# Register loads of TensorE split and moved, and multiplications by zeros added in three places of a fused decoder kernel

## The diff under test

- The reads of `seg_i` (32 positions and 5 experts) leave step 30. The experts and the first 16 positions are read behind the loop, ahead of the last output product; the other 16 positions behind the fifth segment.
- 10 products of an identity matrix with zeros, 512 columns each, stand in step 27 (step 3 of the last batch, counted from 0) ahead of the output product. Behind the loop 12 more stand ahead of the last batch's counts, and 6 ahead of its permutation.
- Of the 17 segments that ran ahead of the windows, 11 instead of 14 now run ahead of the counts, 12 instead of 16 ahead of the permutation, and one more behind it. The first 16 window positions are read in four groups of four, with one segment ahead of each.

```diff
--- before.py
+++ after.py
@@ -38,6 +38,8 @@
 LATE_LO = {0: 5, 1: 6, 2: 7, 3: 8, 4: 9}
 XN_UNIT = 2048.0
 LAST = B - 1
+FIRST_LOADED = 5
+IDLE_PRODUCTS = 10
 WIN = 64
 PARTS_LAST = S // WIN
 RING = 22
@@ -45,7 +47,7 @@
 AT_LOGITS, AT_COUNTS, AT_TABLES, AT_COLUMNS = 3, 4, 5, 6
 SUMS = 3
 STAGED_AT = {"product": 2, "x1": 5, "exp": 9, "std": 13, "logits": 17, "perm": 17}
-MULTIPLIED_AT = {"product": 2, "rows": 8, "logits": 9, "counts": 14, "perm": 16, "starts": 17}
+MULTIPLIED_AT = {"product": 2, "rows": 8, "logits": 9, "counts": 11, "perm": 12}
 
 
 def program(nc, x, ctxT, smask, kmask, wq, wk, wv, wo, xw, ffw, ffscale, masks, tables, consts, causal, out, scratch):
@@ -1260,6 +1262,11 @@
                         transposes(xnrow, proj[:, bank(6, "K"), :]).then_inc(xnT_in_bank, 1)
                     if not (first and l == 0):
                         transpose_probs(v - 1, (l - 1) % 2)
+                    if last and l == AT_LOGITS:
+                        pe.wait_ge(proj_read_by_act, use(b, 4, "K") - 1)
+                        pe.wait_ge(proj_read_by_dve, dve_seen(use(b, 4, "K"), b, 4, "K"))
+                        for _ in range(IDLE_PRODUCTS):
+                            mm(proj[:, bank(4, "K"), :], id_bf[:, :], zeros_bf[:, :], start=True, stop=True)
                     if not (first and l < 2):
                         if first and l % 2 == 0:
                             pe.wait_ge(w_lo_ready, SLICES.index(f"O{(l - 2) // 2}") + 1)
@@ -1286,9 +1293,6 @@
                         router_sums()
                     if last and l == AT_COLUMNS:
                         sort_columns()
-                        pe.wait_ge(tl["tables"], 1)
-                        out_at.extend(load_seg(mybir.EngineType.PE, 0, 0, E_N, SUMS * 512 + (NA - 1) * H))
-                        extra_e.extend(load_seg(mybir.EngineType.PE, 2, 0, EXTRA, E_N - 1))
                     if last and l == 7:
                         for m in range(NA // 2):
                             transpose_sorted(m)
@@ -1358,11 +1362,15 @@
                 t_.then_inc(tl["transposed"], 1)
 
             out_at, extra_e = [], []
+            pe.wait_ge(tl["zeros"], 1)
             batches(pe, body)
             V = B * STEPS
             transpose_probs(V - 1, 1)
             output(V - 2, 6)
             weigh(V - 1, NG - 1)
+            pe.wait_ge(tl["tables"], 1)
+            extra_e.extend(load_seg(mybir.EngineType.PE, 2, 0, EXTRA, E_N - 1))
+            out_at.extend(load_seg(mybir.EngineType.PE, 0, 0, E_N // 2, SUMS * 512 + (NA - 1) * H))
             output(V - 1, 7)
             pe.wait_ge(tl["zeros"], 1)
             pe.wait_ge(tl["sortedT"], 2)
@@ -1387,6 +1395,13 @@
                 while done[0] < min(upto, SEGS):
                     multiply(done[0])
                     done[0] += 1
+
+            multiplies(FIRST_LOADED)
+            out_at.extend(load_seg(mybir.EngineType.PE, 0, E_N // 2, E_N, SUMS * 512 + (NA - 1) * H))
+            def idle_products(n):
+
+                for _ in range(n):
+                    mm(banks[:, out_bank[0], :], id_bf[:, :], zeros_bf[:, :], start=True, stop=True)
 
             multiplies(MULTIPLIED_AT["rows"])
             pe.wait_ge(x2_ready, B)
@@ -1398,11 +1413,14 @@
             pe.wait_ge(x1_ready, B)
             token_logits(y_flat)
             multiplies(MULTIPLIED_AT["counts"])
+            pe.wait_ge(tl["sortedT"], NA // 2)
+            idle_products(12)
             pe.wait_ge(lb["onehot"], 1)
             pe.wait_ge(logits_read, B + 1)
             mm(ot[:, 0:TT * E_N], tri_bf[:, 1], last_oh[:, :], start=True, stop=True).then_inc(lb["counts"], 1)
             mm(y_flat[:, 0:TT * E_N], tri_bf[:, 0], last_oh[:, :], start=True, stop=True).then_inc(lb["counts"], 1)
             multiplies(MULTIPLIED_AT["perm"])
+            idle_products(6)
             pe.wait_ge(lb["perm"], TT)
             pe.wait_ge(lb["rows_lo"], 1)
             pe.wait_ge(tl["sortedT"], NA // 2)
@@ -1420,9 +1438,12 @@
                     last_i[0:1, a:b], engines=[mybir.EngineType.PE], min_val=0, max_val=top,
                     skip_runtime_bounds_check_because="a start is below the rows' number, and an expert ends ahead of a bound below it")[1]
 
+            multiplies(done[0] + 1)
             edges = load_last(E_N, E_N + PARTS_LAST - 1, E_N - 1)
-            starts = list(load_last(0, 16, 8 * P - 2 * WIN))
-            multiplies(MULTIPLIED_AT["starts"])
+            starts = []
+            for a in range(0, 16, 4):
+                multiplies(done[0] + 1)
+                starts = starts + list(load_last(a, a + 4, 8 * P - 2 * WIN))
             pe.wait_ge(lb["x_copied"], 1)
             pe.wait_ge(lb["x_added"], 1)
 
```

## The computation

```python
x = x + attn(layernorm(x), wq, wk, wv, wo)          # 16 heads, 4 KV heads, block top-k
x = x + xattn(ctx, ctx, mask, kmask, layernorm(x), Wq, bq, Wk, bk)
# expert layer, on layernorm(x)
logits = jnp.einsum('bsd,ed->bse', x, router_w)
probs = softmax(logits); top1_w = max(probs); top1_idx = argmax(probs)
w_scaled = jnp.clip(jnp.round(weight / 0.5), -1, 1) * scale[:, None]
for e_idx, mask_e in enumerate(expert_masks):        # 32 experts
    y = jnp.einsum('bsi,oi->bso', x, w_scaled * mask_e)
    out = jnp.where((top1_idx == e_idx)[..., None], y * top1_w[..., None], out)
```

## Baseline

| what | value |
|---|---|
| runs | 344.11 us median of 3 (340.42 to 345.27) |
| profiled execution | 342.43 us, span of the trace 340.5 us |
| busy share of the span | TensorE 89%, VectorE 69%, ScalarE 67%, GpSimd 56% |
| granted TensorE clock, 0 to 240 us | 1.00 |
| 240 to 262 us | 0.84 (TensorE busy 18.99 of 22.00 us) |
| 262 to 310 us | 1.00 |
| 302 to 310 us | TensorE busy 2.70 of 8.00 us, VectorE 7.36 |
| 310 to 314 us | 0.63 (TensorE busy 4.00 of 4.00 us) |
| 314 to 318 us | 0.94 |
| 280 to 283 us, 283 to 287 us | VectorE busy 1.54 of 3.00 and 4.00 of 4.00 us |

### One profiled run, no edit

One profiled execution on the slowest core, in us unless ns is written; L12 is line 12 of the kernel. 1 busy time (PEld: TensorE's weight loads), 2 busy tenths in 40 slices (PEclk: granted clock), 3 DMA queues, 4 the chain that ended last, 5 costly groups with the idle time before them and its releaser, 6 DMA issues.

```text
span 340.5 us, 7238 instructions
## 1 busy us (share of the span) xinstructions
PE 301.6 (89%) x2191; PEld 263.6 (77%) x2192; DVE 233.7 (69%) x877; ACT 226.8 (67%) x618; POOL 189.1 (56%) x197
## 2 busy tenths in 40 slices
PE   7898899999999989999998999999599986567991
PEld 3566798888889979898988889888599876445970
DVE  3577667856557778748667875758959839999062
ACT  2778899797867887886888698967568665120000
POOL 6476575776647766545687557453635890112053
PEclk9999999999999999999999999999789999997996
DMA  8995014336000000000000000000000130002011
GB/s 242 359 394 100 2 32 93 58 69 126 0 2 0 3 1 2 1 0 0 0 0 0 0 0 2 0 3 2 0 2 35 63 96 0 3 0 65 3 63 62
DMA packets 6253, 16.02 MB, mean 47 GB/s; under 512 B 784, under 2 KB 3024, under 8 KB 6224
## 3 DMA queue, kind: packets, MB, share of 16 engines
q0 software_dynamic: 2192, 7.28, 9.1%
q1 hardware_dynamic: 3728, 7.90, 6.6%
q10 hardware_dynamic: 304, 0.49, 0.6%
HBM read 17.73 MB, written 2.13 MB: 58 GB/s over the span
## 4 chain that ended last, share of the span: by engine, by line
PE 53%; DVE 17%; ACT 14%; issue 10%; DMA 2%; POOL 1%; DVEq 1%; SPq 0%; ACTq 0%
PE banks L1158 9%; PE wide L1193 9%; PE banks L1175 6%; ACT pp L503 4%; PE wide L1204 4%; PE wide L1194 4%; PE banks L1164 3%; PE banks L1173 3%; PE banks L1379 3%; PE banks L1184 3%; ACT qs L459 3%; DMA experts<-in_wq_dram 2%; ACT oT_hi L452 2%; PE banks L1151 2%; PE banks L1434 2%
## 5 line engine op out<-in xcount | busy, mean ns | idle before, releaser
L328 POOL TENSOR_TENSOR qs<-qs,tab_sb 128x512 f32<-128x512 f32 (+1 forms) x48 | 53.9, 1124 | 43.4 <-ACT qs L459 43.4
L1193 PE MATMUL wide<-pp,values 128*128 128x256 f32 x128 | 41.4, 406 | 7.0 <-ACT pp L503 5.6
L331 POOL TENSOR_TENSOR qs<-qs 128x512 f32<-128x512 f32 x32 | 41.6, 1300 | 10.4 <-DVE qs L595 6.5
L458 ACT ACTIVATE qs<-banks 64x512 f32<-64x512 f32 (+1 forms) x48 | 25.2, 524 | 28.0 <-PE banks L1158 25.0
L1175 PE MATMUL banks<-kt,qs 128*128 128x264 f32 x128 | 42.5, 414 | 0.0
L1204 PE MATMUL wide<-w_hi,oT_hi 128*128 128x256 f32 x128 | 38.9, 304 | 4.0 <-DVE oT_lo L595 4.0
L390 POOL TENSOR_TENSOR experts<-experts,tern_h 128x512 f16<-128x512 f16 (+1 forms) x32 | 38.8, 1215 | 1.8 <-DVE tern_h L707 1.8
L1204 PE MATMUL wide<-w_lo,oT_hi 128*128 128x256 f32 x128 | 36.1, 282 | 0.0
L1204 PE MATMUL wide<-w_hi,oT_lo 128*128 128x256 f32 x128 | 36.0, 281 | 0.0
L595 DVE TENSOR_TENSOR oT_lo<-wide,oT_hi 128x512 fp32r<-128x512 f32 x32 | 22.1, 691 | 15.6 <-ACT oT_hi L452 15.5
L529 ACT ACTIVATE pp<-pp,small 128x256 f32<-128x256 f32 x64 | 32.2, 503 | 0.0
(11 more groups left out here) (244 smaller groups left out, 871.8 us busy)
## 6 DMA issues: line engine op xcount, KB each, us to landing
experts<-in_masks_dram POOLq DMA_DIRECT2D x8, 512.0 KB, 6.6
experts<-in_wq_dram SPq DMA_DIRECT2D x4, 512.0 KB, 13.7
xscore<-scratch_rows SPq DMA_DIRECT2D x4, 264.0 KB, 3.3
experts<-in_wo_dram SPq DMA_DIRECT2D x2, 512.0 KB, 13.3
spill<-in_wo_dram SPq DMA_DIRECT2D x2, 512.0 KB, 12.5
rows<-in_x_dram SPq DMA_DIRECT2D x1, 768.0 KB, 14.5
experts<-in_wk_dram SPq DMA_DIRECT2D x1, 512.0 KB, 4.5
tab_sb<-in_tables_dram SPq DMA_DIRECT2D x1, 512.0 KB, 8.8
```

The source lines that it names most:

```text
L328: nc.gpsimd.tensor_tensor(sw, sw, (sin_sb if width == 1 else sinq_sb)[:, :].unsqueeze(1).to_broadcast([P, width, S]), ALU.mult).then_inc(s ...
L331: nc.gpsimd.tensor_tensor(dst, dst, sw, ALU.add).then_inc(rotation_done, 1)
L1193: mm(ot[:, h * S:(h + 1) * S], values[:, 0, g * D:(g + 1) * D], pT[:, h, 0:S], start=True, stop=False)
```

## Expected

The last quarter's end was taken as set by TensorE's queue, VectorE's staging and TensorE's granted clock. Gains of 1.6 + 1.1 + 1.5 + 0.3 = 4.5 us take 344.1 to 339.6 us, range 335.5 to 343.5 us.

## Measured

The kernel now needs 0.84% less time.

| | before | changed |
|---|---|---|
| median of 20 runs each | 341.96 us | 338.25 us |
| lowest, highest | 338.67, 345.27 us | 337.68, 341.27 us |
| mean | 341.50 us | 338.84 us |
| ratio of the runs, 95% interval | | 0.9916 [0.9893, 0.9939] |

By the ratio the kernel became faster by 0.84%, 2.9 us of 342 us; the medians lie 3.7 us apart and the means 2.7 us. The three runs that stood ahead of the prediction had a median 2.15 us above that of the 20. Of the changed kernel's 20 runs, 15 lie between 337.68 and 338.43 us and four between 340.59 and 341.27 us. The traced execution is one of the four (341.17 us, span 339.4 us), so its rows show both what the change gives and what it costs in such a run.

A forecast was written before the change was run, and what follows sets the result against it.

The forecast's parts named there:

- Step 27: Last batch: ten zero products fill TensorE's 2.49 us gap ahead of the output product and hold the clock; gain 1.6 us.
- Step 30: Moving 37 register loads (1.64 us) behind the loop gains 1.1 us, as GpSimd's sorted rows may take back part.
- Reading window positions between kept segments: Behind the loop: reading positions between segments gives perhaps 0.3 us more.
- Full clock in the windows: Behind the loop: eighteen zero products and kept-back segments fill idle time around the counts; some 3 us at half clock return 1.5 us.
- The way to a slower end: Behind the loop: zero products overrun their operands, or 12 at half clock delay the counts about 2.5 us; 348 us.

## Looking back

### Why the prediction was right, and where its sum was off

The prediction gave 339.6 us, 1.3% less than 344.1 us, in a range of 335.5 to 343.5 us. Measured were 338.25 us and 0.84% less. Direction and range held; the gain of 4.5 us was too large by half against the 2.9 us of the ratio, and two terms were wrong. The time came out below the 339.6 us although the gain was smaller, because the 344.1 us that the sum starts from, a median of three, was 2.15 us above the median of 20.

The largest single part of the gain is that 37 register loads of TensorE no longer stand ahead of the scores of step 31: that step took 5.96 us instead of 7.83 us. The rest is a clock that no longer falls in two places where TensorE sets the pace, step 27 (1.38 us) and the windows (1.47 us), less 0.82 us that the new order behind the loop costs. With the step 27 products and the moved loads alone, the kernel's ratio was 0.9938 [0.9905, 0.9971], against 0.9916 [0.9893, 0.9939] for the whole change; the intervals overlap, so the times do not show what the rest of the change adds. Each of the two alone could not be told from no change (1.0015 and 0.9983, both intervals with 1 in them), and the new order alone was not run. So the parts rest on distances in traces, one execution of each kernel, and only kernels with the moved loads and at least one more part were faster beyond the noise.

- **Step 27, predicted 1.6 us: right in an execution whose clock would have fallen there.** The argument was that ten zero products fill a gap of 2.49 us and hold the clock, and that part of the gain ends in a wait for VectorE's rows. Between two marks, VectorE's operations that split the results of step 27 and of step 28 into high and low parts, it took 8.02 us before and 6.64 us after, 1.38 us less, and the wait for VectorE's rows grew from 0.31 to 1.59 us. In the five traces of kernels with the products it took 6.64 to 6.66 us, in the three of kernels without them 8.01 to 8.36 us. The half speed ended earlier than the 250.7 us that the prediction read: the granted clock was 0.50 up to 249 us and 1.00 from 250 us on. What the prediction left out is that the clock can fall again later: with these products alone the step gained, and the windows of the last batch then took 21.71 us instead of 20.87 us. That keeping the first fall away brought on the later ones is not shown; with only these products taken out of the changed kernel, the clock fell in step 27 and at 293 us too.
- **Step 30, predicted 1.1 us: the term was too small.** It took 0.5 us off the 1.64 us of loads, as GpSimd's sorted rows might hold step 31 back. They did not hold the path: between VectorE's splits ahead of the scores of step 31 and behind them it took 5.96 us instead of 7.83 us, 1.87 us less, and 5.95 or 5.96 us in every trace with the loads moved. TensorE did wait 0.30 and 0.42 us for GpSimd's rows in the changed kernel, but where it had waited 1.20 us for ScalarE before. From there to VectorE's one-hot rows, the operand of the last batch's counts, it is 22.23 us in both kernels, so VectorE handed the whole lead on and nothing was given back. The loads cost nothing in their new places, which are waits of TensorE for VectorE (1.50 us ahead of the last output product and 2.84 us behind the fifth segment, in the kernel before 1.50 and 2.87 us).
- **Reading window positions between kept segments, predicted 0.3 us of gain: wrong, it costs 0.82 us.** The step said that segments hide the loads. They do in part, but four more segments of 0.44 us now stand between the last row of the table of positions and the first window, where before they ran in idle time ahead of the permutation. The first window comes 3.58 us after the table instead of 2.76 us. With the step 27 products and the moved loads kept and all behind the loop in the old order, it was 2.75 us again.
- **Full clock in the windows, predicted 1.5 us: the size was right, half of its reason was not.** The reason was that 18 zero products and the kept-back segments fill TensorE's idle time around the counts. The windows took 19.40 us instead of 20.87 us, 1.47 us less. With the old order and no zero products they took 20.86 us. But it is not the zero products that do it: without them the windows took 19.26 us, and the mean time stayed at 338.84 us. What remains is the order, in which alone those two kernels differ. In the 8 us ahead of the first window TensorE was busy for 2.70 us before and for 6.31 us after, and in the four traces with the new order the windows took 19.26 to 19.61 us, in the four with the old order 20.86 to 21.71 us. Whether the kept segments or the loads in small groups do it was not tried apart.
- **The way to a slower end, that 12 products at half clock delay the counts by about 2.5 us: the delay came in some executions, the slower end did not.** The prediction put such an end at 348 us. Traced, the products took over 4 us at half clock, VectorE waited 2.95 us for the counts, and the execution took 341.17 us; at full clock they took 2.54 us, VectorE did not wait, and it took 338.47 us. Four of 20 executions lie between 340.59 and 341.27 us. They lie 2.8 us above the median on average and so cost the mean some 0.55 us; without them its gain of 341.50 - 338.84 = 2.66 us would be about 3.2 us. The pair of traces without the delay differs by more, 3.8 us, also because the traced execution of the kernel before (342.43 us) lay 0.9 us above its mean.

In those traces the parts add up: 1.38 + 1.87 - 0.82 + 1.47 = 3.90 us, against 3.8 us between the spans. That the predicted 4.5 us came near it is in part luck: the loads were put 0.77 us too low and the reading of positions 1.12 us too high. The timing adds what the traces cannot say: the best execution moved only from 338.67 to 337.68 us, which fits the 1.87 - 0.82 = 1.05 us of the two parts that do not hang on the clock. The rest comes from executions that lose less to the clock. How often the clock falls at each place was not counted, so this last split is an inference from the times.

The Trainium skill, page "TensorE: Matmul & The Clock Gate", section "Part 1: The HAM clock gate", says that the clock takes two levels only, and that the moment at which it rises to the full one varies from run to run of the same kernel. The traces agree with the first: stretches of 2 us inside a fall show 0.50 and those outside show 1.00. They show a larger difference between runs than the second speaks of: the clock of the same changed kernel fell at 293 us in one execution and, ahead of the last window, at no place in another.

### What to carry to other kernels

Register loads in an engine's queue are time on the path of all that stands behind them; place them in a wait that the engine has anyway, and check by the distance between two fixed marks that nothing downstream takes the gain back. Work kept back to cover a wait must not be longer than what it covers, or it moves the next stage (here by 0.82 us); what it gives the clock has to be weighed against that. Products that only hold a clock are work at half clock too: ahead of an operand that others wait for, leave room for the time that they take there (here 4.17 us instead of 2.54 us), and judge them by many executions, since one trace shows one place of the fall.

### What the runs showed of the hardware that was not expected

The same kernel can lose clock in one execution and keep it in another, and where it falls sets what it costs. At half clock from 293 to 307 us, where VectorE set the pace (busy 12.92 of 14.00 us), the changed kernel without the zero products behind the loop still took 338.12 us; with them, an execution whose clock fell in that stretch took 341.17 us, since 12 products stood ahead of the counts.

One operation of VectorE on bf16 rows took 1.40 us instead of 0.29 us, just as GpSimd multiplied two tiles. Here are VectorE and GpSimd in the last batch of the kernel with the moved loads alone, then VectorE's same operation in the kernel before, in its third batch and in its last:

```profile
271.47 1.40 DVE L856 TENSOR_SCALAR bias_x<-bias_x 128x512 bf16<-128x512 bf16 x1
```

```profile
271.42 1.29 POOL L328 TENSOR_TENSOR qs<-qs,tab_sb 128x512 f32<-128x512 f32 x1
```

```profile
221.78 1.13 DVE L856 TENSOR_SCALAR bias_x<-bias_x 128x512 bf16<-128x512 bf16 x1
...
269.18 0.29 DVE L856 TENSOR_SCALAR bias_x<-bias_x 128x512 bf16<-128x512 bf16 x1
```

GpSimd's operation began 0.05 us earlier and ended at 272.71 us, and VectorE's ended 0.16 us after that. In the last batch of the kernel before, the two did not meet. In its third batch they did: a multiplication of GpSimd ran from 221.16 to 222.76 us, and VectorE's operation ended 0.15 us after it. The Trainium skill, page "SBUF — State Buffer", section "Who interferes with whom", says that an operation of VectorE in a two-port mode and one of GpSimd exclude each other: the one that begins first holds the shared ports for its whole instruction, and the other waits. These rows agree if VectorE's operation ran in such a mode, which no row shows; no run was made for it. So a change that only moves when operations meet can cost about 1 us in an execution by this alone.
